# A six-block graph network on one core: two-column score matmuls, a layer norm finished one unit later, and both attention transposes copied by ScalarE

## The chip, the cores and the metric

One core of one Trainium2 chip. The metric is the device time of the kernel in microseconds (us), as the median of several executions; lower is better. Engines are named TensorE (PE in the profile), VectorE (DVE), ScalarE (ACT), GpSimd (POOL) and SyncE (SP, which issues all DMAs here).

## The reference, cut to what matters

There are 32 graphs of 256 nodes with 256 features, and one adjacency matrix for each graph. Six attention blocks follow one another; `W`, `a` and the slope differ from block to block.

```python
# blocks 0 and 5 ("projecting"): slope 0.1 / 0.2; block 5 keeps only the 16 largest weights of a row
h = x @ W
e = leaky_relu(h @ a1 + (h @ a2).T)          # e[i, j] = s[i] + d[j]
e = where(adj == 0, -1e9, e)
x = layernorm(x + elu(softmax(e) @ h))
# blocks 1 to 3 (feed-forward): three layers, mask = adj + eye, then an outer layernorm over all three
e = leaky_relu(x @ w_s + (x @ w_d).T + b)
h = layernorm(x + softmax(masked e) @ x) * g1 + beta1
x = layernorm(h + gelu(h @ W1 + b1) @ W2 + b2) * g2 + beta2
# block 4: slope 0.2, mask = adj + eye
x = layernorm(x + softmax(masked leaky_relu(x @ w_src + (x @ w_dst).T + b)) @ x)
```

For each node `i` a block needs one source score s[i] and, spread over all rows, the target score d[j] of every other node.

## The kernel before

The work unit is a pair of graphs (512 tokens, four tiles of 128 rows). There are 16 units for a block and 96 in all, numbered straight through, so that units 0 to 15 are block 0, units 16 to 63 the three feed-forward layers, 64 to 79 block 4 and 80 to 95 block 5. The state between blocks stays in SBUF (`state`), and DMAs carry a unit from it and back.

The order on every engine is written by hand. Step `k` works at the same time on three or four units: on `k` (block `cur`) the end of the unit, on `k+1` (`mid`) the softmax weights, their transpose and the mixing, on `k+2` (`front`) the scores, and on `k+3` the transpose of the input. `drive` unrolls the first and last steps of a block and loops over the others. Engines meet only at semaphores, and each engine takes its queue strictly in the order written.

For a unit `g` outside the feed-forward layers the pieces are these:

- `turn_x` transposes the unit's input on TensorE into the two banks `TR`, and ScalarE copies them to `xT` (`copy_xT`, L563).
- `target_scores` (L1168) multiplies `dst_rep`, the vector w_d repeated 128 times as the stationary operand, with `xT`, 512 columns wide, twice (one for each half of the features). The result in `d_bank` is d[j] spread over all 128 rows.
- `source_scores` (L1180) does eight matmuls with `xT` as the stationary operand and one moving column w_s each; the result is s, one column for a tile, in `s_bank`.
- `project` (L1197, blocks 0 and 5 only) computes the projected values into the banks `ACC`; ScalarE copies them to `values` (L651).
- `scores` on VectorE: the mask (L767 in blocks 0 and 5), the copy of s to `s_col` (L774), four tensor-tensor-reduces that add the mask to d and find each row's maximum (L785), and four small instructions (L791 to L799) that end in `exp_bias`.
- ScalarE: `exps_steep` (L535) and `exps_flat` (L540), four instructions each.
- `weights` on VectorE (L825, L847); in block 5 it also finds the 16th largest weight and removes those below it (L834 to L850).
- `turn_attn` (L1110) transposes the weights into `TR`; ScalarE copies the first half to `attnT` (L589) and, outside the feed-forward steps, VectorE the second (`copy_attnT`, L861). `mix` (L1134) multiplies.
- The end of a unit: in blocks 0 and 5 ELU on ScalarE (L547) and two wide additions on VectorE (L875, L899), in block 4 the residual (L912); then the layer norm: statistics (L707, L712, L715), 1/sqrt on GpSimd (L484), and `finish` (L721), which scales the unit with four VectorE instructions in the same step. Then SyncE stores it (L424 to L428).

In the feed-forward layers the scores of units 18 to 63 come from `row_sums` on VectorE (L814); `target_scores` then only spreads `d_sum` by four transposes (L1166), and ScalarE copies both halves of `attnT` (L589, L593) and applies the second layer norm (L601, bias `shift` from L1010). Each of these steps has 48 + 96 long matmuls besides. The order of TensorE outside the feed-forward steps is in these lines:

```python
target_scores(k, g2, cur, front, d_bank)
if front in PROJ:
    project(k, g2, front)
if front in (4, 5):
    source_scores(k, g2, cur, front, s_bank)
...
turn_attn(g)
if front in (0, 1):
    source_scores(k, g2, cur, front, s_bank)
mix(k, g, cur, mid, 0); turn_x(k + 3, front, g); mix(k, g, cur, mid, 1)
```

Of the kernel before, what the change touches and what calls it, by code (L numbers as in the profile page):

```python
# [11 lines left out]
P = 128  # L12
# [19 lines left out]
LAST = UNITS - PAIRS  # L32

# [5 lines left out]
def graph_stack(nc, x, adj, w0, a0_src, a0_dst, attn_w, attn_b, w1, b1, w2, b2, g1, beta1, g2, beta2,  # L39
# [7 lines left out]
    with ctx:  # L47
# [17 lines left out]
        dst_rep = sb("dst_rep", [P, 2, KT, P])  # L65
# [43 lines left out]
        shift = sb("shift", [P, T])  # L109

# [79 lines left out]
        shift_ready = sem("shift_ready")  # L190
        n_turned = sem("n_turned")
# [37 lines left out]
        def s_unit(g, b):  # L229

            low = g < ROW_FIRST if isinstance(g, int) else b == 0
            return g if low else g - (ROW_LAST - ROW_FIRST + 1)

# [42 lines left out]
        def _(sp):  # L276
# [36 lines left out]
            def load_mask(g, b):  # L313
                if known(g):
                    sp.wait_ge(max_ready, g)
                if b == 1 and isinstance(g, int):
# [44 lines left out]

            def load_edges(g, near):
# [6 lines left out]
            def step(k, par, prev, cur, mid, front):  # L369
# [22 lines left out]
                if k_is(k, 4 * PAIRS):  # L392
# [5 lines left out]
                      .then_inc(wproj_in, 16)  # L398
                if cur not in FFN and mid is not None:
# [6 lines left out]
                if front == 0:  # L406
                    sp.wait_ge(loops_made, k + 3)
                    sp.sem_inc(taken, 1)
                    sp.dma_start(edges[:, rows(k + 2), :], loop_mask[:, :, :]).then_inc(edges_saved, 16)
                if cur not in FFN and front not in FFN and front is not None:  # L410
                    load_edges(k + 3, front)
                if cur not in FFN and mid not in FFN:
                    load_front(k + 4, front)
                if cur is not None and cur not in FFN:

                    sp.wait_ge(normed[0], k + 1)
                    sp.sem_inc(taken, 1)
                    if k_is(k, FIRST_RAW):
                        sp.wait_ge(chunk_split, 4)
                        sp.sem_inc(taken, 1)  # L420
                    where = rows(k - cur * PAIRS)
                    src = y[:, par, :, :]
                    if cur == BLOCKS - 1:
                        sp.dma_start(out_t[:, where, :], src).then_inc(out_saved, 16)  # L424
                    else:
                        sp.dma_start(state[:, where, :], src).then_inc(y_saved, 16)
                    if cur == 0:
                        sp.dma_start(x_outer[:, where, :], src).then_inc(outer_saved, 16)  # L428
# [44 lines left out]
        def _(pool):  # L473
# [12 lines left out]
            def step(k, par, prev, cur, mid, front):  # L486
# [17 lines left out]
                if cur is not None and cur not in FFN:  # L504
                    rsqrt(0, k)
# [9 lines left out]
        def _(act_e):  # L515
# [35 lines left out]
            def copy_xT(g, near):  # L551
# [3 lines left out]
                for u in range(KT):  # L555
                    act_e.wait_ge(x_turned, 2 * s_unit(g, near) + u + 1)
                    if known(g) and u == 0:
                        act_e.wait_ge(scored, g)
                        if not by_rows(g - 1, before):
                            act_e.wait_ge(s_scored, s_unit(g - 1, before) + 1)  # L560
                        if before in PROJ:
                            act_e.wait_ge(projected, proj_unit(g - 1, before) + 1)
                    act_e.activation(xT[:, u, :], TR[u][:, :], ACT.Copy).then_inc(xT_ready, 1)  # L563

            def step(k, par, prev, cur, mid, front):
# [5 lines left out]
                if k_is(k, -2):  # L571
                    copy_xT(0, 0)
                if cur in PROJ:
# [4 lines left out]
                    if k_is(k, LAST):  # L578
                        act_e.wait_ge(y_saved, 16 * 2 * PAIRS)
                    elu_part(elu_r, ACT.Relu, elu_pos)  # L580
                    elu_part(elu_e, ACT.Exp, elu_exp)
                if cur in FFN and not inner:
                    for ft in range(4, FT - 1):
                        gelu(k, cur, ft)
                if mid is not None:
# [5 lines left out]
                    if inner:  # L591
                        act_e.wait_ge(attn_turned, 2 * g + 2)
                        act_e.activation(attnT[:, 1, :, :].rearrange("p a n -> p (a n)"), TR[1][:, :], ACT.Copy)\  # L593
                            .then_inc(attnT_d, 1)
# [22 lines left out]
                early = mid not in FFN and front is not None  # L617
                if early and cur not in FFN and front in (4, 5):
                    exps_steep(k + 2)
                    exps_flat(k + 2, front)  # L620
                if mid not in FFN:
                    copy_xT(k + 3, front)
                if early and not (cur not in FFN and front in (4, 5)):
                    exps_steep(k + 2)
                    if front != 0:
                        exps_flat(k + 2, front)
# [13 lines left out]
                if mid in FFN:  # L640
                    exps_steep(k + 2)
                    exps_flat(k + 2, front)
                if front in PROJ:
                    a = proj_unit(k + 2, front)
                    act_e.wait_ge(projected, a + 1)
                    if known(k + 2):
                        act_e.wait_ge(mixed, 2 * (k + 2))
                    if front == TOPK and isinstance(k, int):
                        act_e.wait_ge(outer_added, PAIRS)
                    for c in range(2):  # L650
                        act_e.activation(values[:, 2 * c:2 * c + 2, :].rearrange("p a n -> p (a n)"), ACC[c][:, :],  # L651
                                         ACT.Copy).then_inc(values_ready, 1)
                if front == 0:
# [6 lines left out]
        def _(dve):  # L660
# [14 lines left out]
            def prepare(b):  # L675
# [4 lines left out]
                if b >= 2:  # L680
                    dve.wait_ge(scored, (b - 1) * PAIRS)
                dve.tensor_scalar(dst_rep[:, b % 2, :, :], columns(b, 1).unsqueeze(2).to_broadcast([P, KT, P]),
                                  1.0 / BIG, None, ALU.mult).then_inc(prep_ready, 1)
# [74 lines left out]
            def scores(g, mid, s_bank, d_bank):  # L758
# [11 lines left out]
                else:  # L770
                    dve.wait_ge(s_scored, s_unit(g, mid) + 1)
                if known(g):
                    dve.wait_ge(bias_ready, g)
                dve.tensor_scalar(s_col[:, :], s_sum[:, :] if by_rows(g, mid) else s_bank[:, 0:T],  # L774
                                  score_b[:, mid:mid + 1], None, ALU.add).then_inc(s_ready, 1)
# [43 lines left out]
            def weights(g, mid):  # L819
# [9 lines left out]
                if mid == TOPK:  # L829

                    n = 3 * (g - LAST)
                    dve.sem_inc(taken, 1)
                    for t in range(T):
                        last = dve.max(top_a[:, t, :], attn[:, t, :])  # L834
                    last.then_inc(top_step, 1)
                    dve.wait_ge(top_step, n + 1)
                    dve.sem_inc(taken, 1)
                    for t in range(T):
                        last = dve.match_replace(masked[:, t, :], top_a[:, t, :], attn[:, t, :], -1.0)  # L839
                    last.then_inc(top_step, 1)  # L840
                    dve.wait_ge(top_step, n + 2)
                    dve.sem_inc(taken, 1)
# [474 lines left out]
```

## Time and profile before

| | |
|---|---|
| median of 3 runs (lowest, highest) | 2243.9 us (2242.26, 2247.66) |
| the profiled execution, its span | 2252.94 us, 2251.2 us |
| TensorE, VectorE, ScalarE, GpSimd busy | 90%, 84%, 58%, 10% |
| mean granted TensorE clock | 0.947 |

The span runs from the first to the last instruction. A row of the timeline gives start, length, engine, line, operation and tiles, and in brackets how long the engine was idle before it and what it had waited for. [...] TensorE's ends are modelled, so that starts are the safer reading there. [...]

### The profile page before, as it was taken

The numbers are of one execution on the slowest core, as the hardware profiler recorded it, in microseconds if no ns is written. First come the engines' busy times: TensorE is split into PE (matmuls) and PEld (weight loads), VectorE is DVE, ScalarE is ACT, GpSimd is POOL, SyncE is SP. The second block draws the span as 40 slices with busy tenths as digits, with TensorE's granted clock in tenths as the row PEclk, the third lists the DMA queues.
The fourth block names the chain that finished last, engine by engine and source line by source line (L and its number), as shares of the span: only waits on it lengthen the run. The fifth ranks groups of instructions, "written<-read, shape, count | busy, mean of one in ns | idle before, by whom it ended". The sixth has DMA issues, their size and how long they took to land. (4 is left out here: it accounts for less than half of the span.)

```text
span 2251.2 us, 39726 instructions
## 1 busy us (share of the span) xinstructions
PE 2032.2 (90%) x11697; PEld 1740.3 (77%) x11697; DVE 1901.8 (84%) x6489; ACT 1315.3 (58%) x2523; POOL 215.9 (10%) x184
## 2 busy tenths in 40 slices
PE   7999799999999999999999898899998887777774
PEld 6787698888888888888887787788786665655663
DVE  4888688888888888888889999999987766788887
ACT  3767476666666666777665566566554333344443
POOL 1111000000000000000000111111110000000000
PEclk8999799999999999999999999999998888888887
DMA  6666211111112211111122112121112444333332
GB/s 190 214 214 210 99 53 62 61 61 61 61 66 74 84 62 49 48 56 61 62 76 99 59 61 79 58 77 62 69 70 82 186 167 172 114 111 110 112 112 75
DMA packets 103031, 213.76 MB, mean 95 GB/s; under 512 B 7906, under 2 KB 65296, under 8 KB 102928
## 3 DMA queue, kind: packets, MB, share of 16 engines
q1 hardware_dynamic: 102928, 212.52, 26.3%
q8 instruction: 48, 0.79, 0.1%
q14 instruction: 55, 0.45, 0.1%
HBM read 52.06 MB, written 16.78 MB: 31 GB/s over the span
## 5 line engine op out<-in xcount | busy, mean ns | idle before, releaser
L525 ACT ACTIVATE act<-bank,vec 128x512 f32<-128x512 f32 x384 | 265.2, 691 | 385.2 <-PE bank L1085 287.5
L1098 PE MATMUL bank<-w_hi,act_hi 128*128 128x256 f32 x1536 | 449.0, 292 | 12.1 <-DVE act_lo L935 12.1
L1100 PE MATMUL bank<-w_lo,act_hi 128*128 128x256 f32 x1536 | 430.4, 280 | 0.0
L1101 PE MATMUL bank<-w_hi,act_lo 128*128 128x256 f32 x1536 | 430.2, 280 | 0.0
L484 POOL TENSOR_TENSOR rstd<-var_eps,neg_half 128x4 f32<-128x4 f32 x160 | 196.2, 1227 | 1908.5 <-DVE var_eps L715 1908.5
L1083 PE MATMUL bank<-h_hi,w_hi 128*128 128x512 f32 x768 | 320.7, 418 | 51.1 <-DVE y L912 40.7
L935 DVE TENSOR_TENSOR act_lo<-act,act_hi 128x512 fp32r<-128x512 f32 x384 | 256.4, 689 | 68.6 <-ACT act_hi L526 63.8
L1084 PE MATMUL bank<-h_lo,w_hi 128*128 128x512 f32 x768 | 309.6, 403 | 0.0
L1085 PE MATMUL bank<-h_hi,w_lo 128*128 128x512 f32 x768 | 309.0, 402 | 0.0
L1098 PEld LDWEIGHTS bank<-w_hi,act_hi 128*128 128x128 f32 x1536 | 289.5, 188 | 20.8 <-DVE act_lo L935 15.1
L1100 PEld LDWEIGHTS bank<-w_lo,act_hi 128*128 128x128 f32 x1536 | 289.3, 188 | 5.3
L1101 PEld LDWEIGHTS bank<-w_hi,act_lo 128*128 128x128 f32 x1536 | 289.4, 188 | 0.0
L526 ACT ACTIVATE act_hi<-bank,vec 128x512 fp32r<-128x512 f32 x384 | 265.4, 691 | 0.0
L535 ACT ACTIVATE attn<-masked,exp_bias 128x256 f32<-128x256 f32 x384 | 163.7, 498 | 166.5 <-DVE exp_bias L799 166.4
L707 DVE BATCH_NORM_STATS2 stats<-y 128x6 f32<-128x256 f32 x640 | 224.2, 413 | 2.3
L1083 PEld LDWEIGHTS bank<-h_hi,w_hi 128*128 128x128 f32 x768 | 147.5, 192 | 98.6 <-issue 59.6
L1134 PE MATMUL bank<-values,attnT 128*128 128x256 f32 x736 | 201.9, 424 | 12.1 <-ACT attnT L589 7.5
L1168 PE MATMUL bank<-xT,dst_rep 128*128 128x512 f32 x200 | 127.8, 774 | 79.4 <-ACT xT L563 70.8
L1134 PE MATMUL bank<-x_mix,attnT 128*128 128x256 f32 x800 | 185.1, 385 | 9.9 <-DMA x_mix<-state 9.6
L1134 PEld LDWEIGHTS bank<-values,attnT 128*128 128x128 f32 x736 | 148.6, 212 | 39.1 <-issue 11.7
L589 ACT ACTIVATE attnT<-bank 128x512 f32<-128x512 f32 x96 | 58.2, 606 | 206.0 <-PE bank L1110 206.0
L1085 PEld LDWEIGHTS bank<-h_hi,w_lo 128*128 128x128 f32 x768 | 147.8, 192 | 35.7
(92 smaller groups left out, 3514.5 us busy)
## 6 DMA issues: line engine op xcount, KB each, us to landing
x_front<-state SPq DMA_DIRECT2D x80, 512.0 KB, 3.3
x_mix<-state SPq DMA_DIRECT2D x80, 512.0 KB, 2.9
state<-y SPq DMA_DIRECT2D x64, 512.0 KB, 2.9
act<-in_adj_dram SPq DMA_DIRECT2D x32, 512.0 KB, 3.9
x_front<-in_x_dram SPq DMA_DIRECT2D x16, 512.0 KB, 4.4
x_mix<-in_x_dram SPq DMA_DIRECT2D x16, 512.0 KB, 3.9
x_outer<-y SPq DMA_DIRECT2D x16, 512.0 KB, 3.7
adj_mask<-edges SPq DMA_DIRECT2D x64, 128.0 KB, 2.0
```

Of the source, the lines that this page charges most:

```text
L484: pool.tensor_tensor(rstd[i][:, :], var_eps[i][:, :], neg_half[:, :], ALU.pow).then_inc(rstd_ready[i], 1)
L525: act_e.activation(act[:, ft % 2, :], HID[ft % 4][:, :], ACT.Gelu, bias=vec[:, c:c + 1])
L526: act_e.activation(act_hi[:, ft % 4, :], HID[ft % 4][:, :], ACT.Gelu, bias=vec[:, c:c + 1])\
L707: last = dve.bn_stats(stats[i][:, t, :], buf[:, t, :])
L935: dve.tensor_tensor(act_lo[:, ft % 4, :], act[:, ft % 2, :], act_hi[:, ft % 4, :].bitcast(F32), ALU.subtract).then_inc(act_split, 1)
L1083: pe.matmul(o, w1_hi[:, c, col], h_hi[:, c, :], start=(c == 0), stop=False)
L1084: pe.matmul(o, w1_hi[:, c, col], h_lo[:, c, :], start=False, stop=False)
L1085: last = pe.matmul(o, w1_lo[:, c, col], h_hi[:, c, :], start=False, stop=(c == KT - 1))
L1098: pe.matmul(o, act_hi[:, ft % 4, col], w2_hi[:, ft, :], start=(ft == 0 and t % 2 == 0), stop=False, skip_group_check=True)
L1100: pe.matmul(o, act_hi[:, ft % 4, col], w2_lo[:, ft, :], start=False, stop=False, skip_group_check=True)
L1101: last = pe.matmul(o, act_lo[:, ft % 4, col], w2_hi[:, ft, :], start=False, stop=(ft == FT - 1), skip_group_check=True)
L1134: last = pe.matmul(banks(cur, mid)[0][u][:, i * D:(i + 1) * D], attnT[:, u, j, i * P:(i + 1) * P], v[:, u * KT + j, :], start=(j == 0), st ...
```

## The change

- Every unit whose scores come from `xT` now gets them from `source_target`: eight matmuls with `xT` stationary and the two moving columns w_s and w_d (`sd_w`). VectorE copies the d column to `d_sum` and the s column to `s_col` (`take_scores`), and `spread_target` spreads `d_sum` by four transposes, as the feed-forward units did already. `dst_rep` and its 512-column matmuls are gone.
- In blocks 0, 4 and 5 a unit's layer norm is finished one step later (`finished_late`; not for units 15 and 95): in block 0 by VectorE with the same four instructions, in blocks 4 and 5 by ScalarE (`finish_late`) with a bias `shift0` that VectorE computes (`late_shift`). The store follows it, ahead of the other DMAs of the next step.
- `copy_attnT` is gone; ScalarE copies both halves in every step.
- The order of the steps outside the feed-forward layers changes on all engines. VectorE: `weights`, `take_scores`, the search for the 16th weight (`keep_top`), `scores`, and then the end of unit `k`. ScalarE: the values of the unit before, then the late finish, ELU, `attnT`, steep exponentials, `xT`, flat exponentials (in block 5 `xT` comes before `attnT`). TensorE: as in the last part of the diff. SyncE: the store first, `x_mix` last.
- `attn_ready` is given before the reciprocal in blocks 0 to 4.

```diff
@@ SyncE, step
+                if finished_late(k - 1, prev):
+                    store(k - 1, prev, 1 - par)
+                if cur not in FFN and mid not in FFN:
+                    load_front(k + 4, front)
+                if cur not in FFN and front not in FFN and front is not None:
+                    load_edges(k + 3, front)
...
                 if cur not in FFN and mid is not None:
...
                     load_x(k + 1, mid, x_mix, xm_in)
@@ ScalarE
+            def finish_late(g, par):
+                act_e.wait_ge(shift_made, g - AVG0 + 1)
+                for t in range(T):
+                    last = act_e.activation(y[:, par, t, :], y[:, par, t, :], ACT.Identity, bias=shift0[:, t:t + 1],
+                                            scale=rstd[0][:, t:t + 1])
+                last.then_inc(normed[0], 1)
...
+                if mid in PROJ:
+                    copy_values(g, mid)
+                if prev in (4, 5) and finished_late(k - 1, prev):
+                    finish_late(k - 1, 1 - par)
                 if cur in PROJ:
...
                     elu_part(elu_r, ACT.Relu, elu_pos)
                     elu_part(elu_e, ACT.Exp, elu_exp)
...
+                if mid == TOPK:
+                    copy_xT(k + 3, front)
                 if mid is not None:
...
-                    if inner:
-                        act_e.wait_ge(attn_turned, 2 * g + 2)
-                        act_e.activation(attnT[:, 1, :, :]..., TR[1][:, :], ACT.Copy).then_inc(attnT_d, 1)
+                    act_e.wait_ge(attn_turned, 2 * g + 2)
+                    act_e.activation(attnT[:, 1, :, :]..., TR[1][:, :], ACT.Copy).then_inc(attnT_d, 1)
...
+                if mid not in FFN and front is not None:
                     exps_steep(k + 2)
+                if mid not in FFN and mid != TOPK:
+                    copy_xT(k + 3, front)
+                if mid not in FFN and front is not None:
                     exps_flat(k + 2, front)
@@ VectorE
+            def take_scores(g, b, s_bank):
+                dve.wait_ge(s_scored, s_unit(g, b) + 1)
+                if known(g):
+                    dve.wait_ge(scored, g)
+                    dve.wait_ge(bias_ready, g)
+                dve.tensor_copy(d_sum[:, :], s_bank[:, 1:2 * T:2]).then_inc(d_made, 1)
+                dve.tensor_scalar(s_col[:, :], s_bank[:, 0:2 * T:2], score_b[:, b:b + 1], None, ALU.add)\
+                    .then_inc(s_ready, 1)
...
+            def late_shift(g):
+                dve.wait_ge(rstd_ready[0], g + 1)
+                dve.wait_ge(normed[0], g)
+                dve.scalar_tensor_tensor(out=shift0[:, :], in0=mean_var[0][:, :, 0], scalar=-1.0, in1=rstd[0][:, :],
+                                         op0=ALU.mult, op1=ALU.mult).then_inc(shift_made, 1)
...
+                if prev in (4, 5) and finished_late(k - 1, prev):
+                    late_shift(k - 1)
+                if cur not in FFN and front is not None:
+                    take_scores(k + 2, front, s_bank)
+                if mid == TOPK:
+                    keep_top(k + 1)
+                if mid not in FFN and front is not None and cur not in FFN:
+                    scores(k + 2, front, d_bank)
+                if prev == 0 and finished_late(k - 1, prev):
+                    finish(0, k - 1, y[:, 1 - par, :, :])
...
                 if cur in PROJ:
                     elu_first(k, cur)
+                if cur is not None and cur not in FFN:
                     residual(k, par, prev, cur)
+                    moments_of_y(k, par)
+                    if not finished_late(k, cur):
...
+                        finish(0, k, y[:, par, :, :])
...
-                if mid is not None and not inner:
-                    copy_attnT(k + 1)
@@ TensorE
+            def source_target(k, g, cur, front, bank):
+                pe.wait_ge(xT_ready, 2 * (s_unit(g, front) + 1))
...
+                for t in range(T):
+                    for c in range(KT):
+                        last = pe.matmul(bank[:, 2 * t:2 * t + 2], xT[:, c, t * P:(t + 1) * P], sd_w[:, front % 2, c, :],
+                                         start=(c == 0), stop=(c == KT - 1))
+                last.then_inc(s_scored, 1)
...
+            def spread_target(k, g, cur, front, bank):
...
+                    pe.wait_ge(d_made, s_unit(g, front) + 1)
...
+                for t in range(T):
                     last = pe.transpose(bank[:, t * P:(t + 1) * P], d_sum[:, t:t + 1].to_broadcast([P, P]), ident[:, :])
-                    last = pe.matmul(bank[:, :], dst_rep[:, front % 2, c, :], xT[:, c, :], start=(c == 0),
-                                     stop=(c == KT - 1))
...
@@ TensorE, step outside the feed-forward layers
+                        source_target(k, g2, cur, front, s_bank)
+                        spread_target(k, g2, cur, front, d_bank)
...
+                    if mid == TOPK:
+                        if front is not None:
+                            project(k, g2, front)
+                        turn_x(k + 3, front, k)
+                        if not (isinstance(k, int) and k + 3 >= UNITS):
+                            pe.wait_ge(xT_ready, 2 * (s_unit(k + 3, front) + 1))
                         turn_attn(g)
+                    else:
+                        if mid is not None:
+                            turn_attn(g)
+                        if front in PROJ:
+                            project(k, g2, front)
+                        if mid not in FFN:
+                            turn_x(k + 3, front, None if mid is None else g)
                     if mid is not None:
                         mix(k, g, cur, mid, 0)
                         mix(k, g, cur, mid, 1)
```

## Rows read from the trace of the kernel before

**Rows 1.** The page: busy time by engine.

```profile
PE 2032.2 (90%) x11697; PEld 1740.3 (77%) x11697; DVE 1901.8 (84%) x6489; ACT 1315.3 (58%) x2523; POOL 215.9 (10%) x184
```

**Rows 2.** Windows: length, busy us by engine, granted clock, DMA share, GB/s.

```profile
65.00:219.00 154.00, 152.20 (x819) 122.82 (x819) 130.65 (x482) 104.68 (x252) 25.03 (x24) 0.99 0.66 215
...
261.00:1700.00 1439.00, 1376.11 (x8531) 1225.56 (x8530) 1269.78 (x4119) 947.59 (x1662) 143.59 (x108) 0.99 0.18 65
...
1755.00:1915.00 160.00, 131.95 (x635) 101.00 (x636) 112.57 (x499) 58.40 (x132) 12.08 (x12) 0.87 0.45 175
...
1972.00:2218.00 246.00, 195.52 (x887) 150.47 (x886) 216.99 (x784) 113.48 (x273) 13.08 (x13) 0.86 0.31 109
```

**Rows 3.** Line 791 (one a unit), blocks 0, 4, 5: first, last start.

```profile
L791 DVE TENSOR_TENSOR z_max<-s_col,row_max x13: 161/163/165, 65.4 to 219.1; 128x4 f32<-128x4 f32 x13
...
L791 DVE TENSOR_TENSOR z_max<-s_col,row_max x13: 161/161/164, 1755.9 to 1914.9; 128x4 f32<-128x4 f32 x13
...
L791 DVE TENSOR_TENSOR z_max<-s_col,row_max x14: 161/162/164, 1972.3 to 2217.7; 128x4 f32<-128x4 f32 x14
```

**Rows 4.** Timeline of a step of block 0.

```profile
99.86 1.59 PE L1180 MATMUL bank<-wa,xT 128*128 128x1 f32 x13
...
101.49 0.22 DVE L774 TENSOR_SCALAR s_col<-bank,score_b 128x4 f32<-128x4 f32 x1
...
105.72 1.88 PE L1168 MATMUL bank<-xT,dst_rep 128*128 128x512 f32 x4
...
107.54 3.69 PE L1197 MATMUL bank<-w_proj,xT 128*128 128x256 f32 x16
108.45 1.38 DVE L721 TENSOR_SCALAR y<-y,mean_var,rstd 128x256 f32<-128x256 f32 x4 [1.14 <-POOL rstd L484]
```

**Rows 5.** Timeline of a step of block 4.

```profile
1800.33 1.84 PE L1180 MATMUL bank<-vec,xT 128*128 128x1 f32 x16
...
1803.87 0.41 DVE L785 CUSTOM_DVE_ANT_0 masked<-bank,adj_mask 128x256 f32<-128x256 f32 x1
...
1805.84 0.15 DVE L799 SCALAR_TENSOR_TENSOR exp_bias<-s_col,m_col 128x4 f32<-128x4 f32 x1
...
1806.11 1.71 ACT L535 ACTIVATE attn<-masked,exp_bias 128x256 f32<-128x256 f32 x4 [2.81 <-DVE exp_bias L799]
...
1809.31 1.05 ACT L563 ACTIVATE xT<-bank 128x512 f32<-128x512 f32 x2
...
1810.50 3.03 PE L1168 MATMUL bank<-xT,dst_rep 128*128 128x512 f32 x4 [2.49 <-ACT xT L563]
1810.52 0.42 DVE L825 SCALAR_TENSOR_TENSOR attn<-attn,masked 128x256 f32<-128x256 f32 x1
...
1812.02 0.18 DVE L847 RECIPROCAL inv_sum<-row_sum 128x4 f32<-128x4 f32 x1
```

**Rows 6.** Timeline of block 4, TensorE alone, over a change of its clock.

```profile
1813.32 3.41 PE L1180 MATMUL bank<-vec,xT 128*128 128x1 f32 x16
...
1825.95 1.55 PE L1168 MATMUL bank<-xT,dst_rep 128*128 128x512 f32 x3 [1.40 <-ACT xT L563]
```

**Rows 7.** Timeline of a step of block 5.

```profile
2044.97 0.69 DVE L861 COPY attnT<-bank 128x512 f32<-128x512 f32 x1 [0.38 <-PE bank L1110]
...
2050.58 0.17 DVE L715 TENSOR_SCALAR var_eps<-mean_var 128x4 f32<-128x4 f32 x1
...
2053.17 0.16 DVE L868 COPY inv_late<-inv_sum 128x4 f32<-128x4 f32 x1
...
2053.21 3.39 PE L1168 MATMUL bank<-xT,dst_rep 128*128 128x512 f32 x4 [3.37 <-ACT xT L563]
```

**Rows 8.** Timeline, feed-forward layers: spread by transposes, norm by ScalarE.

```profile
286.39 0.60 PE L1166 MATMUL bank<-ident,d_sum 128*128 128x128 f32 x4
...
651.88 2.08 ACT L601 ACTIVATE y<-y,shift,rstd 128x256 f32<-128x256 f32 x4 [0.50 <-DVE shift L1010]
```

**Rows 9.** DMA issues in block 0: size, median us to landing.

```profile
act<-in_adj_dram SPq DMA_DIRECT2D x12, 512.0 KB, 4.0
```

More of the change, by code:

```diff
@@ L360, in save_layer, with store @@
                     .then_inc(y2_saved, 16)
+            def store(g, b, par):
+                sp.wait_ge(normed[0], g + 1)
+                sp.sem_inc(taken, 1)
+                if k_is(g, FIRST_RAW):
+                    sp.wait_ge(chunk_split, 4)
+                    sp.sem_inc(taken, 1)
+                where = rows(g - b * PAIRS)
+                src = y[:, par, :, :]
+                if b == BLOCKS - 1:
+                    sp.dma_start(out_t[:, where, :], src).then_inc(out_saved, 16)
+                else:
+                    sp.dma_start(state[:, where, :], src).then_inc(y_saved, 16)
+                if b == 0:
+                    sp.dma_start(x_outer[:, where, :], src).then_inc(outer_saved, 16)
             def load_edges(g, near):
@@ L398, in step @@
                       .then_inc(wproj_in, 16)
+                if finished_late(k - 1, prev):
[4 more added lines that the diff above has]
+                    load_edges(k + 3, front)
+                if front == 0:
+                    sp.wait_ge(loops_made, k + 3)
+                    sp.sem_inc(taken, 1)
+                    sp.dma_start(edges[:, rows(k + 2), :], loop_mask[:, :, :]).then_inc(edges_saved, 16)
                 if cur not in FFN and mid is not None:
@@ L405, in step @@
                     load_x(k + 1, mid, x_mix, xm_in)
[L406 to L428, printed above, removed]
+                if cur is not None and cur not in FFN and not finished_late(k, cur):
+                    store(k, cur, par)
                 if prev in FFN and cur not in FFN:
@@ L828, in weights @@
                 dve.wait_ge(weights_made, g + 1)
[L829 to L842, printed above, removed]
-                    for t in range(T):
-                        last = dve.max(top_b[:, t, :], masked[:, t, :])
-                    last.then_inc(top_step, 1)
-                    dve.wait_ge(top_step, n + 3)
@@ L1018, in step @@
                         scale_shift_x(f1, prev - 1)
-                early = mid not in FFN and front is not None
-                if early and cur not in FFN:
-                    scores(k + 2, front, s_bank, d_bank)
-                if cur == 0:
-                    residual(k, par, prev, cur)
-                if cur is not None and cur not in FFN:
-                    moments_of_y(k, par)
-                    finish(0, k, y[:, par, :, :])
                 if mid in FFN:
@@ L1035, in step @@
                     split_act(k, 5)
+                if inner and not by_rows(k + 2, front):
+                    take_scores(k + 2, front, s_bank)
                 if mid in FFN:
@@ L1040, in step @@
                     split_act(k, 7)
+                if cur in FFN and not inner:
+                    take_scores(k + 2, front, s_bank)
                 if last_unit:
@@ L1054, in step @@
                 if cur in FFN and not inner:
-                    scores(k + 2, front, s_bank, d_bank)
+                    scores(k + 2, front, d_bank)
             drive(dve, step)
@@ L1228, in step @@
                     down(k, 5)
+                    if not by_rows(g2, front):
+                        spread_target(k, g2, cur, front, d_bank)
                 elif cur in FFN:
```

162 lines of the change are left out of this document (75 added, 87 removed).

## The prediction

> **What bounds the kernel now.** I read the page first: TensorE is busy 90% and VectorE 84% of the span, ScalarE far less [rows 1]. These are averages over parts with different limits, so the next view is the busy time by stretch [rows 2], and with it the period of a unit, from the one instruction that runs once a unit [rows 3]. Four stretches matter.
>
> The feed-forward layers take 1439 of 2251 us, at full clock, with TensorE busy 96% [rows 2]. Their steps keep the same instructions in the same order: scores from row sums, spread by transposes, both halves copied by ScalarE. Only the semaphore for the weights comes one reciprocal earlier, and TensorE asks for it behind other matmuls. I cost this stretch at nothing. So everything must come from the remaining third.
>
> Block 0: (219.1 - 65.4) / 12 = 12.81 us a unit [rows 3]. TensorE is busy 152.2 of 154 us at clock 0.99: it is the bound. VectorE is close behind; it stands 1.14 us before `finish`, waiting for GpSimd's 1/sqrt [rows 4].
>
> Block 4: (1914.9 - 1755.9) / 12 = 13.25 us [rows 3], no engine full: TensorE 132, VectorE 113, ScalarE 58 of 160 us [rows 2]. It is bound by a ring of waits. The maximum leads to `exp_bias`, ScalarE makes both exponentials and then copies `xT`, TensorE has stood idle 2.49 us for that copy when it starts the 512-column scores [rows 5], and then come the source scores and the transpose of the weights, before VectorE may copy its half of `attnT` and begin the next `scores`.
>
> Block 5: (2217.7 - 1972.3) / 13 = 18.88 us [rows 3]. VectorE is busy 217 of 246 us and has hardly an avoidable gap but the wait for 1/sqrt: from the end of L715 (2050.75) to L868 (2053.17) the wait and `finish` take 2.42 us [rows 7].
>
> **The change, part by part.** *Scores.* In block 0 the 512-column pair goes out: from its start to the start of the projection 107.54 - 105.72 = 1.82 us [rows 4]. The second moving column costs nothing I can see: sixteen records take 1.84 us with one column, 0.115 us apart, and that is already the cost of loading weights [rows 5]. Bound: 0 to 0.1 us. Spreading by four transposes shows 0.60 us of busy time including the tail of the last one, about 0.4 us until the next matmul may start [rows 8]; I take 0.4. New is a round trip with nothing between on TensorE: end of the source matmuls (99.86 + 1.59 = 101.45) to VectorE at 101.49, 0.04 us; the copy of a column, 0.22 us [rows 4]; and back, taken from VectorE to ScalarE, 1805.99 to 1806.11, 0.12 us [rows 5]. Together 0.4 us, if VectorE stands ready. Bound above: it arrives late by the length of `weights`, 1.7 us (1810.52 to 1812.20) [rows 5]. Behind the waiting spread are the transpose of the weights, the projection and `mix`.
>
> *Block 0.* TensorE: 12.81 - 1.82 + 0.4 + 0.4 = 11.8 us. VectorE's period loses the 1.14 us wait and the 0.69 us copy and gains 0.22: at most 12.81 - 1.14 - 0.69 + 0.22 = 11.2, so it comes just in time. ScalarE has 104.7 / 12 = 8.7 us a unit [rows 2] and one copy more, 0.6: 9.3. SyncE now issues state, `x_outer`, `x_front`, the adjacency and `x_mix` in one bunch after the late `finish`. The adjacency has landed after 4.0 us with neighbours on the queues [rows 9]; it is issued some 5 us after its mask step and needed 11.8 us after it: 2 to 3 us to spare, less if the two stores stay ahead of it. I cost it at nothing, above at 0.6 us a unit. Gain 1.0 x 12 = 12 us; bounds 0 (VectorE late, or the DMA) and 17 (11.4 us, TensorE's own short gaps gone).
>
> *Block 4.* The new ring: from `exp_bias` 0.12 us to ScalarE, steep, `xT`, flat 1806.11 to 1810.36, together 4.4; `weights` and reciprocal 1.7; `late_shift` about 0.25; the column copy with its waits 0.4; to TensorE and the spread 0.7; maxima and the four small ones 1803.87 to 1805.99, 2.1 [rows 5]. Sum 9.55. VectorE's extra wait instructions are not in it; I take 9.9 us. [...] ScalarE's: shift, then `finish_late`, 2.08 us for the same form [rows 8], two copies of 0.6, and it is free 3.3 us after the shift, where `exp_bias` comes 0.4 + 0.7 + 2.1 = 3.2 us after it: level. [...]
>
> [...] I take 0.9, bounds 0 and 1.7: 10.8 us. Gain 2.45 x 12 = 29 us, bounds 20 and 40.
>
> [...]
>
> *Block 5.* VectorE: 18.88 - 2.42 (wait and `finish`) - 0.61 (`attnT`) [rows 7] + 0.22 (second column) + 0.25 (shift) + 0.1 (waits) = 16.4 us. ScalarE: 113.5 / 13 + 2.08 + 0.6 = 11.4 us: it has room. TensorE: 195.5 / 13 = 15.0, less 2.6 for the clock (28% of 18.88 at half), less 1.8, plus 0.6: 11.2 us. [...] For what it doesn't cover 0.2: 16.6 us. Gain 2.3 x 13 = 30 us, bounds 19 (TensorE late by a further 0.8) and 35.
>
> *The joints* between the stretches hold two steps of block 0's kind, two of block 4's and three of block 5's: 2 + 5 + 7 = 14 us, bounds 6 and 17. In the tail, the ELU of the last unit stands behind the late finish of the one before where it stood behind VectorE's: 0.
>
> **Sum.** 12 + 29 + 30 + 14 = 85 us. The profiled execution took 2253 us, 9 more than the median; so 2168 beside it and **2159 us** as a median.
>
> **The rivals.** A, the forecast: all three gains as worked out. Chance 0.55.
>
> B, hand-overs eat part of it: in block 0 VectorE reaches `take_scores` late and TensorE waits (gain 0), and in block 4 `finish_late` stands on the ring in front of `attnT` and the exponentials, which makes 12 us (gain 15). [...] Against it: VectorE has 0.6 us a unit to spare in block 0. 15 + 30 + 10 = 55: 2189 us. Chance 0.22.
>
> C, more: TensorE's slow stretches leave the ring of block 4 (9.9 us), block 0 runs at 11.4, block 5 at 16.2. 17 + 40 + 35 + 16 = 108: 2136 us. For it: the ring hardly touches TensorE any more. [...] Chance 0.16.
>
> [...] Chance 0.03.
>
> E, the change doesn't do what it says: waits of SyncE put in a new order (store first) hold up a load for the next step, and each step waits as long as before: 2244 us. Against it: each load is issued 4 us or more ahead of its use by the sums above. Chance 0.04.
>
> **How the numbers follow.** The range goes from below C (2130) to above B (2192): 8 in 10 with the edges of A's bounds, and leaves out D and E. A difference under 0.3%, 6.7 us, could not be told from no change. Faster 0.94 (A, B, C and a little), same 0.03 (most of E), slower 0.03 (D).
>
> **What would show it.** The period of L791's successor: 11.8, 10.8 and 16.6 us, and 29 to 33 in the layers as before. The wait of `finish` for 1/sqrt gone. TensorE waiting about 0.4 us for the column copy in block 0. In block 4 ScalarE going from the second `attnT` copy into the exponentials with a gap under 0.3 us. The granted clock between 0.80 and 0.90 in blocks 4 and 5. Wrong would make it: a wait of `adj_mask` for its DMA in block 0, a clock under 0.8, or a changed period in the feed-forward layers, where 0.1 us a unit is already 5 us.

## The result and the profile after

The changed kernel takes 2187.8 us as a median of four runs (2187.1 to 2189.1), the kernel before 2245.8 us beside it (2242.3 to 2255.8): ratio 0.973, 95% interval 0.970 to 0.976. It is faster by 58 us, inside the range of the forecast (2130 to 2192), and 29 us short of its 2159. One of the ten executions of one kernel below (every norm finished at once) took 4849.7 us where the others took 2232.2 to 2240.1, and nothing is read from it.

The windows of the changed kernel, for blocks 0, 4 and 5 (columns as in [rows 2]):

```profile
65.00:222.00 157.00, 148.02 (x820) 133.74 (x819) 124.10 (x481) 113.73 (x266) 26.09 (x24) 0.89 0.62 211
1759.00:1889.00 130.00, 99.02 (x624) 86.86 (x624) 94.31 (x460) 89.56 (x193) 12.08 (x12) 0.97 0.52 207
1936.00:2152.00 216.00, 169.06 (x884) 145.31 (x883) 198.51 (x750) 147.38 (x338) 14.47 (x13) 0.90 0.34 122
```

And the instruction that runs once a unit, now line 822, in the same blocks, which answers to [rows 3]:

```profile
L822 DVE TENSOR_TENSOR z_max<-s_col,row_max x13: 161/162/164, 65.1 to 222.3; 128x4 f32<-128x4 f32 x13
L822 DVE TENSOR_TENSOR z_max<-s_col,row_max x13: 161/164/164, 1759.6 to 1889.1; 128x4 f32<-128x4 f32 x13
L822 DVE TENSOR_TENSOR z_max<-s_col,row_max x14: 161/163/164, 1936.5 to 2151.2; 128x4 f32<-128x4 f32 x14
```

| us a unit | before | forecast | after |
|---|---|---|---|
| block 0 | 12.81 | 11.8 | 13.10 |
| block 4 | 13.25 | 10.8 | 10.79 |
| block 5 | 18.88 | 16.6 | 16.51 |

So the two later blocks take what was forecast, and block 0 is not faster but slightly slower. The clock rose in blocks 4 and 5 (0.87 to 0.97, 0.86 to 0.90) and fell in block 0 (0.99 to 0.89), where VectorE now waits for a transfer. These are means of a window: at any one time the traces show 1.00, called full clock here, or 0.50. Here are the longest waits of block 0 in the changed kernel (who waited, for whom, us in total, times, longest):

```profile
DVE adj_mask L801 <- DMA act<-in_adj_dram: 16.6, 12, 2.7
ACT attn L555 <- DVE exp_bias L830: 16.0, 11, 2.7
ACT values L591 <- PE bank L1174: 13.5, 12, 1.3
PEld bank L1220 <- DVE d_sum L788: 10.0, 12, 2.0
PE bank L1220 <- DVE d_sum L788: 9.0, 12, 1.9
```

The first line is new: 16.6 / 12 = 1.4 us a unit. The view of the transfers in block 0 gives one part of the reason: the adjacency, which had landed after 4.0 us [rows 9], takes 6.0.

```profile
x_outer<-y SPq DMA_DIRECT2D x12, 512.0 KB, 4.3
act<-in_adj_dram SPq DMA_DIRECT2D x12, 512.0 KB, 6.0
x_front<-in_x_dram SPq DMA_DIRECT2D x11, 512.0 KB, 5.2
```

SyncE's own timeline in one such step shows the bunch. Two stores and `x_front` are ahead of the adjacency, all issued within 2.1 us, and the issue of the adjacency alone takes 1.08 us:

```profile
146.17 0.50 SPq L387 DMA_DIRECT2D state<-y  x1
146.76 0.54 SPq L389 DMA_DIRECT2D x_outer<-y  x1
147.72 0.39 SPq L352 DMA_DIRECT2D x_front<-in_x_dram  x1
148.30 1.08 SPq L342 DMA_DIRECT2D act<-in_adj_dram  x1
```

It was issued at 148.30, and the mask that needs it starts at 154.46, in the timeline of that step below. The other part is that the load goes out later. Before the change it was issued 3.0 us after the start of a mask:

```profile
100.71 0.68 DVE L767 TENSOR_SCALAR adj_mask<-act 128x1024 int8<-128x1024 int32 x1
...
103.73 0.39 SPq L329 DMA_DIRECT2D act<-in_adj_dram  x1
```

Now the stores ahead of it wait for the late finish, and the late finish stands behind the scores, which need the mask:

```profile
141.62 0.69 DVE L801 TENSOR_SCALAR adj_mask<-act 128x1024 int8<-128x1024 int32 x1 [0.91 <-DMA act<-in_adj_dram]
...
144.59 1.38 DVE L745 TENSOR_SCALAR y<-y,mean_var,rstd 128x256 f32<-128x256 f32 x4
```

From 141.62 to 148.30 are 6.7 us; over the twelve units of block 0 it is 6.4 to 8.6 us, 7.1 in the mean. From the issue to the next mask are 6.0 us in the mean. The sum is the unit, 13.1 us: from mask to late finish, stores, load and the next mask runs a ring that holds block 0.

TensorE, which has finished the two-column matmuls, waits 1.68 us for the column copy, since VectorE comes late out of the step before, which the mask had held up. The eight two-column matmuls are sixteen records there (x16), the four transposes are four (x4):

```profile
149.78 1.84 PE L1205 MATMUL bank<-sd_w,xT 128*128 128x2 f32 x16
...
153.09 0.16 DVE L788 COPY d_sum<-bank 128x4 f32<-128x4 f32 x1
...
153.31 1.11 PE L1220 MATMUL bank<-ident,d_sum 128*128 128x128 f32 x4 [1.68 <-DVE d_sum L788]
...
154.46 0.69 DVE L801 TENSOR_SCALAR adj_mask<-act 128x1024 int8<-128x1024 int32 x1 [1.09 <-DMA act<-in_adj_dram]
```

### The profile page after: what moved, and what is told of

It is laid out like the page before. It is cut to its first block and busy times, and to the rows that moved or that the text cites. A ratio compares the mean times of both kernels' runs of the same rounds, so it can differ in the third digit from the quotient of the medians.

```text
span 2185.2 us, 40030 instructions
## 1 busy us (share of the span) xinstructions
PE 1950.9 (89%) x11697; PEld 1733.9 (79%) x11697; DVE 1844.3 (84%) x6399; ACT 1408.8 (64%) x2696; POOL 219.4 (10%) x184
## 5 line engine op out<-in xcount | busy, mean ns | idle before, releaser
L1174 PE MATMUL bank<-values,attnT 128*128 128x256 f32 x736 | 180.5, 401 | 26.9 <-issue 11.4
L1174 PE MATMUL bank<-x_mix,attnT 128*128 128x256 f32 x800 | 185.8, 386 | 10.8 <-DMA x_mix<-state 10.5
L856 DVE SCALAR_TENSOR_TENSOR attn<-attn,masked 128x256 f32<-128x256 f32 x384 | 140.3, 422 | 46.7 <-ACT masked L560 46.5
L1174 PEld LDWEIGHTS bank<-x_mix,attnT 128*128 128x128 f32 x800 | 151.8, 194 | 31.1 <-DMA x_mix<-state 11.0
```

The source lines that it names most:

```text
L1174: last = pe.matmul(banks(cur, mid)[0][u][:, i * D:(i + 1) * D], attnT[:, u, j, i * P:(i + 1) * P], v[:, u * KT + j, :], start=(j == 0), st ...
```

## The experiments

Each kernel was timed in three rounds beside the kernel before, on the same chip; ratios are to that. The kernel before moved between medians of 2243.0 and 2254.6 us from chip to chip, and its single runs between 2236.9 and 2259.6. A changed kernel's own runs lay within 1 to 5 us of each other, within 8 in two cases. The changed kernel was timed on one chip only, so a difference of a few us between two changed kernels is taken as real only where the units in the traces show it too. Block 0 of the changed kernel also moves by itself: it took 13.10 us a unit there and 12.74 and 12.88 in two kernels whose edits leave it alone (two sets of banks, late finish by VectorE).

**The adjacency first.** In block 0 SyncE issues it at the head of the step.

```diff
+                if cur == 0 and front == 0:
+                    load_edges(k + 3, front)
                 if finished_late(k - 1, prev):
                     store(k - 1, prev, 1 - par)
```

> The changed kernel (2187.8 us), but in block 0 SyncE issues the load of the adjacency first in the step, ahead of the late store. Theory: block 0 stays at 13.1 us a unit because the adjacency lands late behind the two stores and x_front (the mask waits 1.4 us a unit for it); with it gone the unit takes 11.8 us, as forecast: about 2188 - 14 x 1.3 = 2170 us, and no wait of adj_mask on its DMA. Rival: the hand-over of the d column and the lower clock hold block 0; the mask's wait only hides them. Then the unit stays at 12.7 to 13.1 us and the time at 2183 to 2188.

Measured: 2179.2 us, ratio 0.969 (0.966 to 0.973). The wait of the mask is gone and block 0 goes from 13.10 to (211.5 - 64.7) / 12 = 12.23 us a unit. That is 0.87 of the 1.3 us a unit, and 9 of the 18 us, that the theory wanted: the result lies between the theory and its rival. The units take either 11.2 or 12.9 us. The window of block 0 in this run:

```profile
65.00:211.00 146.00, 142.87 (x814) 128.86 (x813) 122.81 (x476) 110.81 (x263) 25.80 (x24) 0.92 0.68 226
```

TensorE is busy 98% of it and still gets only 0.92 of its clock. The timeline of TensorE there, over one of the slow stretches:

```profile
156.97 1.84 PE L1207 MATMUL bank<-sd_w,xT 128*128 128x2 f32 x16
159.07 0.65 PE L1222 MATMUL bank<-ident,d_sum 128*128 128x128 f32 x4 [0.26 <-DVE d_sum L790]
159.56 1.62 PE L1152 MATMUL bank<-ident,attn 128*128 128x128 f32 x8
160.97 4.33 PE L1238 MATMUL bank<-w_proj,xT 128*128 128x256 f32 x14
```

The clock goes to 0.50 within the transposes of the weights (1.62 us for eight records, 1.04 at full clock; 0.50 over 161.00:163.00), behind the two-column matmuls, a wait of 0.26 us and the spread. No longer wait stands in front of it. The unit before has the same rows and the same wait, and its clock stays at 1.00, so these rows alone don't settle when it falls:

```profile
145.73 1.84 PE L1207 MATMUL bank<-sd_w,xT 128*128 128x2 f32 x16
147.83 0.65 PE L1222 MATMUL bank<-ident,d_sum 128*128 128x128 f32 x4 [0.26 <-DVE d_sum L790]
148.31 1.04 PE L1152 MATMUL bank<-ident,attn 128*128 128x128 f32 x8
```

**The 512-column target scores put back**, in the changed kernel and in the one with the adjacency first. The two-column matmuls stay for the source scores, their second column unused; the wide matmuls replace the column copy, the wait for it and the spread.

```diff
-                for t in range(T):
+                for t in range(T if by_rows(g, front) else 0):
                     last = pe.transpose(bank[:, t * P:(t + 1) * P], d_sum[:, t:t + 1].to_broadcast([P, P]), ident[:, :])
+                for c in range(0 if by_rows(g, front) else KT):
+                    last = pe.matmul(bank[:, :], dst_rep[:, front % 2, c, :], xT[:, c, :], start=(c == 0), stop=(c == KT - 1))
```

> The changed kernel with the 512-column target scores put back in place of the column copy and the spread by transposes (the two-column matmul stays, its second column isn't used). TensorE then does 1.82 - 0.4 - 0.4 = 1.0 us more a unit. Theory: only block 4 has TensorE on its ring, 10.55 + 1.0 = 11.5 us a unit and 16 us in all; block 0 waits for the adjacency and block 5 for VectorE, so they stay within 0.2 us a unit: 2204 us, 2200 to 2210. Rival: the two-column scores are what the gain comes from in all three blocks: 1.0 x 48, 2236 us.

> The adjacency first in block 0, and the 512-column target scores put back in all blocks. [...] Block 4 as in the run with wide target scores, 12.5 us: 2206 - 14 x 0.7 = 2196 us. Rival: the slow clock in block 0 comes from waiting, not from the narrow matmuls; the clock stays near 0.92 and the unit is at 13.0 us or above: 2206 us or more.

Measured: 2206.0 us (ratio 0.981) and 2198.8 us (0.977). Against 2187.8 and 2179.2 the new target scores are worth 18 and 20 us, nearly all of it in block 4 (12.50 and 12.24 us a unit for 10.79 and 10.90). With the adjacency first the windows of block 0 and the unit's line of the second kernel read:

```profile
66.00:212.00 146.00, 146.00 (x818) 123.44 (x817) 123.02 (x469) 112.74 (x265) 26.30 (x24) 1.00 0.68 226
...
L828 DVE TENSOR_TENSOR z_max<-s_col,row_max x13: 161/161/164, 66.2 to 212.2; 128x4 f32<-128x4 f32 x13
```

(212.2 - 66.2) / 12 = 12.17 us at clock 1.00 with the wide matmuls, 12.23 us at clock 0.92 with the copy and the spread. That is the 0.7 us a unit of the expected sum: with the wide target scores alone block 0 took (223.0 - 68.2) / 12 = 12.90 us. At full clock TensorE saves 0.9 us a unit (11.24 for 12.16), and the slow units take it back. Block 4 had been expected at 11.5 us in the first of the two; it took (1909.6 - 1759.6) / 12 = 12.5, for its clock fell as well (0.97 to 0.91). That the sum came out right (2206 for 2204) is in part luck: the twelve units of block 4 alone cost 20.5 us where all sixteen had been put at 16, block 0 took 0.2 us a unit less, which is within what it moves by itself, and the profiled execution lay 3 us above the median.

**The two-column matmuls between the halves of the mixing**, for units 5 to 15 of block 0, with the adjacency first.

```diff
                         mix(k, g, cur, mid, 0)
+                        if scored_early(k, cur):
+                            source_target(k, k + 3, cur, front, s_bank)
                         mix(k, g, cur, mid, 1)
```

> As the run with the adjacency first (2179.2 us), and in block 0 TensorE does the two-column matmuls of the next unit between the two halves of the mixing (11 of 16 units) instead of right ahead of the spread, so that the round trip for the column lies behind the second half. [...] Theory: the slow stretches follow on the run of narrow work (two-column matmuls, wait, spread, transposes); broken up by the mixing it doesn't bring them, the clock goes to 0.98 or more and the unit to 11.2 us: 2179 - 11 x 1.0 = 2168 us. Rival: it is the amount of narrow work in a unit and not its place; clock 0.92 and 12.0 to 12.3 us, 2176 to 2180 us.

Measured: 2170.5 us, ratio 0.965 (0.958 to 0.971). The window of block 0 and its unit:

```profile
65.00:203.00 138.00, 135.67 (x816) 118.32 (x815) 123.39 (x477) 106.74 (x258) 25.05 (x24) 0.99 0.72 239
...
L824 DVE TENSOR_TENSOR z_max<-s_col,row_max x13: 161/162/520, 64.9 to 203.7; 128x4 f32<-128x4 f32 x13
```

(203.7 - 64.9) / 12 = 11.57 us at clock 0.99. The same instructions in the same number, in another order, are granted 0.99 where they had 0.92. The forecast's 11.8 us a unit is reached, and passed. The theory's clock came and its 11.2 us did not: units of 11.26 and 11.72 us alternate, and why wasn't looked into. Nor does the run tell what kept the clock up, since the edit does two things: it breaks up the run of narrow work, and it takes away the wait of 0.26 us ahead of the spread (as the wide matmuls do). The idle time as a whole hardly differs, 0.19 us a unit for 0.26.

**Two sets of banks for the mixing in block 4** (ten of its sixteen steps).

```diff
-                        pe.wait_ge(y_ready, g)
+                        pe.wait_ge(y_ready, g - 1 if cur == 4 and not isinstance(k, int) else g)
...
+            return ACC if cur == 4 and not isinstance(k, int) and par == 0 else banks(cur, mid)[0]
```

> The changed kernel, but in the looped steps of block 4 (10 of 16) the mixing of odd units goes to the two banks that the projection uses elsewhere, so that a unit's mixing needn't wait until VectorE has read the unit before. Theory: the ring of block 4 goes through that wait: exp_bias, residual 1.8, mix 3.5, source and target 1.9, column copy and spread 1.1, maxima 2.1 make the 10.55 us; without it the ring of the forecast holds, 9.9 us: 2188 - 10 x 0.65 = 2181 us. Rival: ScalarE's late finish ahead of the attnT copies holds the ring, and it stays at 10.4 to 10.6 us and 2187 us.

Measured: 2181.1 us, ratio 0.970 (0.967 to 0.974), as expected. It rests on these lines of the changed kernel's timeline, one unit of block 4:

```profile
1845.45 1.06 PE L1190 MATMUL bank<-ident,x_front 128*128 128x128 f32 x8 [0.83 <-ACT attnT L633]
1845.96 0.15 DVE L830 SCALAR_TENSOR_TENSOR exp_bias<-s_col,m_col 128x4 f32<-128x4 f32 x1
...
1846.27 1.66 DVE L943 SCALAR_TENSOR_TENSOR y<-bank,inv_late,x_mix 128x256 f32<-128x256 f32 x4 [0.16 <-issue]
...
1848.04 3.69 PE L1174 MATMUL bank<-values,attnT 128*128 128x256 f32 x16 [1.52 <-issue]
...
1851.56 1.84 PE L1205 MATMUL bank<-sd_w,xT 128*128 128x2 f32 x16
...
1853.44 0.16 DVE L788 COPY d_sum<-bank 128x4 f32<-128x4 f32 x1 [0.85 <-PE bank L1205]
...
1853.66 0.65 PE L1220 MATMUL bank<-ident,d_sum 128*128 128x128 f32 x4 [0.25 <-DVE d_sum L788]
...
1854.54 0.42 DVE L816 CUSTOM_DVE_ANT_0 masked<-bank,adj_mask 128x256 f32<-128x256 f32 x1 [0.81 <-PE bank L1220]
```

VectorE ends `exp_bias` at 1846.11, and the residual, which the change put behind it, ends at 1847.93. TensorE, idle for 1.52 us, starts the mixing at 1848.04, since it may not overwrite the banks that the residual reads. (The profile puts this wait down to "issue" in seven of the twelve units and to VectorE's `y`, the residual, in five; the experiment settles it.) Before the change the residual stood ahead of the scores (L785 at 1803.87 [rows 5]):

```profile
1800.52 1.66 DVE L912 SCALAR_TENSOR_TENSOR y<-bank,inv_late,x_mix 128x256 f32<-128x256 f32 x4 [0.31 <-issue]
```

From the mixing on each waits for the other in turn, up to `exp_bias` of the next unit, 10.56 us later. With two sets of banks most units take 9.7 to 10.1 us, and three of twelve 11.3 to 11.4, with TensorE at a low clock for a stretch (0.52 over 1774.50:1781.30); mean (1880.2 - 1756.4) / 12 = 10.32. The granted clock of block 4 falls from 0.97 to 0.89. VectorE now waits for the second exponentials before `weights`, as the forecast's ring has it:

```profile
1791.26 1.70 ACT L564 ACTIVATE masked<-masked,exp_bias 128x256 f32<-128x256 f32 x4
1792.99 0.43 DVE L860 SCALAR_TENSOR_TENSOR attn<-attn,masked 128x256 f32<-128x256 f32 x1 [0.35 <-ACT masked L564]
```

**Both of these, all three, and a fourth edit**, the two-column matmuls between the halves in block 4 too.

> The adjacency first in block 0 and two sets of mixing banks in block 4. Theory: both gains add, 2188 - 18 - 7 = 2163 us. Rival: neither was the limit, 2183 to 2188 us.

> Adjacency first, two sets of mixing banks in block 4 and the two-column matmuls between the halves of the mixing in block 0. Theory: the gains add: 2171.4 - 11 = 2160 us. Rival: 2169 to 2172 us, as without the last one.

> As the run with all three (2165.3 us), and the two-column matmuls stand between the halves of the mixing in block 4 too (units 68 to 78). [...] Theory: in block 4 the slow stretches come from waiting, which the move doesn't shorten (xT is ready only 0.8 us after the first half of the mixing, so a wait moves there): clock 0.87 to 0.91, 10.2 to 10.5 us a unit, 2164 to 2168 us. Rival: as in block 0 it is the run of narrow work; clock 0.97 and 9.9 us, 2165 - 11 x 0.4 = 2161 us.

Measured: 2171.4 us (ratio 0.966), 2165.3 (0.962, 0.956 to 0.969) and 2165.3 (0.961, 0.957 to 0.965). The first two gains add: 9 and 7 us alone, 16 together. The kernel with both misses its expected time by 8 us, because that counted 18 us for the adjacency. The one with all three misses it by 5, because the moved matmuls gave 6 us where 11 were counted (9 on top of the adjacency alone). In the last run block 4 took 10.24 us a unit for 10.32, as the theory had it, at a clock of 0.94 for 0.89, which lies between the theory's 0.91 and the rival's 0.97. There the move raises the clock and hardly the speed. Three small edits beat the changed kernel by 22 us.

**Every norm finished at once**, as before the change: `finished_late` returns False.

> The changed kernel, but every unit's norm is finished in its own step by VectorE, as before; everything else stays. Theory: block 5 is VectorE's, so it takes 1.12 us of wait and 1.38 us of finish, less 0.2 for the shift, 2.3 us a unit: 16.6 to 18.9, 37 us in 16 units. In block 4 the finish stands between the moments and the weights of the next step: VectorE's own round is 10.5 - 0.9 of slack + 2.5 = 12.1 us, + 1.5 x 15 = 23 us. Block 0 gets its stores later and so the adjacency earlier, but VectorE needs 11.2 + 1.1 = 12.3 us: - 0.8 x 14 = -11 us. Sum 2188 + 37 + 23 - 11 = 2237 us. Rival: the late finish isn't what brings the gain, and the time stays below 2210 us.

Measured: 2236.1 us, ratio 0.996 (0.993 to 0.998). Block 5 takes 18.68 us a unit, 2.17 more, and block 4 11.86, 1.07 more. So the changed kernel without its late finish is 48 us slower, 28 of them (13 x 2.17) in the 13 regular units of block 5. Block 0 didn't get the 11 us it was expected to; it has 13.18 us a unit at clock 0.88.

**The late finish by VectorE instead of ScalarE** in blocks 4 and 5.

```diff
-                if prev == 0 and finished_late(k - 1, prev):
+                if prev in (0, 4, 5) and finished_late(k - 1, prev):
                     finish(0, k - 1, y[:, 1 - par, :, :])
```

> The changed kernel, but in blocks 4 and 5 VectorE does the late finish, as in block 0, after the scores, and ScalarE none. Theory: block 5 is bound by VectorE and gets 1.29 - 0.2 = 1.1 us a unit more, 17 us; in block 4 the ring runs through the residual, ahead of which the finish now stands: + 1.3 us a unit, 20 us: 2225 us. Rival: ScalarE's late finish, 2.1 us ahead of the attnT copies, holds block 4; without it block 4 goes to 10 us and the whole to 2188 + 17 - 8 = 2197 us.

Measured: 2242.4 us, ratio 0.999 (0.997 to 1.001), 17 us more than the theory. Block 5 is as expected, 17.58 us (+1.07). Block 4 takes 13.68 us, 2.9 more where 1.3 were expected. The finish stands ahead of the residual, TensorE waits for both, and its clock goes from 0.97 to 0.73. The window of block 4 and the wait in its timeline:

```profile
1761.00:1925.00 164.00, 132.58 (x624) 112.40 (x624) 106.02 (x491) 64.96 (x144) 13.08 (x12) 0.73 0.41 163
...
1816.77 1.38 DVE L743 TENSOR_SCALAR y<-y,mean_var,rstd 128x256 f32<-128x256 f32 x4
...
1818.06 1.65 DVE L941 SCALAR_TENSOR_TENSOR y<-bank,inv_late,x_mix 128x256 f32<-128x256 f32 x4
...
1819.81 2.46 PE L1170 MATMUL bank<-values,attnT 128*128 128x256 f32 x7 [2.56 <-issue]
```

**The second half of `attnT` by VectorE** outside the feed-forward steps, after the scores.

> The changed kernel, but outside the feed-forward steps VectorE copies the second half of attnT, after the scores. Theory: block 5 takes 0.6 us more of VectorE, 10 us; in block 4 the copy is later than ScalarE's (it has to wait for the scores, some 1.5 us), and the input's transposes and the mixing wait for it, but mixing waits for the residual anyway, which the copy pushes back by 0.65: + 0.65 x 15 = 10 us; block 0 is hidden behind the adjacency: 2208 us. Rival: the ScalarE copy is too slow where it stands, and giving one back costs nothing or gains: 2188 us or less.

Measured: 2213.9 us, ratio 0.985 (0.981 to 0.990), 6 us more than expected. Block 5 took 17.10 us (+0.59, as expected) and block 4 11.69 (+0.90, expected 0.65), with units of 10.9 and 12.6 us and a clock of 0.92. The three parts, each taken out alone, cost 18 (target scores), 48 (late finish) and 26 us (copy), 92 together where the whole change gave 58. So they are not shares of the 58. The new order of the steps, which came with them, is undone by no run, and what it is worth by itself stays open.

## Why the prediction was right, and where its size was off

**The bound and the untouched stretch**: right. The feed-forward layers took 1398.2 us before and 1400.5 after, from unit 18 to unit 64, under the 0.1 us a unit that the forecast named as a sign against it.

**Block 5**: right in mechanism and size, 16.51 us for 16.6. VectorE's sum of instructions held, and the two reverse edits priced its terms at 2.17 us (forecast 2.42 less 0.25 for the shift) and 0.59 us (0.61). No run shows the 0.2 us that the forecast adds for what isn't covered: in block 5 of the changed kernel no wait of VectorE for a matmul is among its waits, and the unit took 16.51 us at a clock of 0.90.

**Block 4**: the number was right by luck, 10.79 us for 10.8, since the ring was the wrong one. The working had 9.9 us for the ring through the exponentials and 0.9 for the clock. No run shows that 0.9, or its bound of 1.7, as it was counted; it was the author's estimate. What the trace before the change shows is the same sixteen source records in 1.84 us at a granted clock of 1.00 [rows 5] and in 3.41 us at 0.50 [rows 6], the second behind an idle time of 2.49 us and the wide scores. In the changed kernel the clock cost almost nothing (0.97; one unit in twelve took 12.22 us), and a ring that the prediction doesn't name held the block at 10.56: mixing waits until the residual has been read out of its banks, and the change put the residual behind the scores. Two sets of banks uncovered the forecast's ring, 9.7 to 10.1 us, and with it slow stretches that cost 0.4 us a unit.

**Block 0**: the step that failed is the one that costs the new order of the transfers "at nothing, above at 0.6 us a unit". The mask waited 1.4 us a unit for the adjacency, and the prediction had named that very wait as what would make it wrong. Both terms were too small. That the load is "issued some 5 us after its mask step" came out as 7.1 us in the mean, because the late finish alone ends 4.4 us after the mask starts (141.62 to 145.97) and three issues follow it. The landing was taken from [rows 9], 4.0 us, although the change puts two stores and a load ahead of it; queued so it measured 6.0. That makes 13.1 where the forecast had 9 and 2 to 3 us to spare.

A second term was missing: the clock of block 0 was taken as it stood, 0.99. It fell to 0.89, and with the adjacency early it was still 0.92, which cost 1.0 us a unit (12.23 for the 11.24 of its units at full clock). A third erred the other way: those 11.24 us show that TensorE's own sum, 11.8, was 0.6 too high. What goes with the fall is two-column matmuls, wait, spread and transposes in one piece; which of them brings it wasn't taken apart. The clock was costed for blocks 4 and 5 and not for block 0. In block 4 a longer wait did go with a lower clock (2.56 us and 0.73 in the run with the late finish by VectorE, 1.52 us and 0.97 in the changed kernel); in block 0 with the adjacency first it was 0.92 with TensorE busy 142.9 of 146 us.

**The sum**: the span fell by 66.0 us. Block 0 gave -3.5 for +12, block 4 29.5 for 29, block 5 30.7 for 30 and the joints 12 for 14 (10 of it between blocks 4 and 5, 2 at the other two); the feed-forward layers lost 2, hardly by chance, since every kernel with the change took 1399.9 to 1402.2 us there. That leaves 19 us, of which block 0 is 15.5. The other 10 of the 29 us are nearly all the starting point: the profiled execution before lay 7 to 9 us over its median, and the one after on it (2188.1 for 2187.8), so a difference of profiles doesn't carry over to the medians.

**The rivals**: B's total (2189 us) is almost the measured one, but not its mechanism. Its lost gain in block 0 came, for another reason; nothing was lost in block 4, and in block 0 VectorE is late for the column (1.68 us above) mostly because the adjacency is late: with the adjacency first, TensorE's wait for it in block 0 fell from 9.0 us in total to 3.1. C's slow stretches did leave block 4 (0.97), but its time didn't come, since the longer ring held it; without that ring (two sets of banks) the clock was 0.89. E's mechanism, a load held up behind a store that goes first, is what happened in block 0; in blocks 4 and 5 no wait for a transfer is among the longest. D, a kernel slower than before, didn't come. What a low clock goes with is seen in the run with the late finish by VectorE, where block 4 had a clock of 0.73 and took 13.68 us a unit, against 13.25 before the change.

**The other signs**: the wait for 1/sqrt is gone. TensorE waited 9.0 / 12 = 0.75 us for the column copy in block 0 where 0.4 was named. In block 4 ScalarE stood 10.8 / 12 = 0.9 us ahead of the exponentials, not under 0.3, and the clock, 0.97, left the 0.80 to 0.90 that was named. ScalarE's wait is the sign that the ring ran elsewhere.

## What to carry to other kernels

When a step is moved, follow its transfers through the queue, from the instruction that releases the first of them: here the same load took 3.7, 4.0 or 6.0 us to land with different transfers ahead of it, and its issue moved by 4 us. For every step that is put later, ask not only who waits for its result but who waits for the buffer that it reads. And where TensorE is the bound, check after a cut in its work whether the clock is still the same: in block 0, with the adjacency first, a different order of the same matmuls, which also hid a short wait, was worth 0.7 us of 12.2 (clock 0.92 to 0.99).

## What the runs showed of the hardware

In block 0 with the adjacency first, TensorE's clock fell with hardly any idle time before it. TensorE was busy 142.9 of 146 us and was granted 0.92; the clock went to 0.50 behind two-column matmuls, a wait of 0.26 us and the spread, in seven of the twelve units. With 512-column matmuls in place of the wait and the spread, and the two-column ones still there, it stayed at 1.00; with the two-column matmuls between wide ones, and no wait, it was 0.99. So in block 0 the two-column matmuls alone didn't bring the fall. What does, the narrow work in one piece or the short wait within it, wasn't taken apart.

In block 0 the fourth issue of a bunch on SyncE's queue took longer. In the changed kernel the adjacency's took 0.67 to 1.19 us in the nine units of block 0 where the two stores, `x_front` and it came in close order, and 0.37 to 0.52 us in the three where `x_front` came later. In all nine it ended 3.2 us after the first store's issue had begun. With the adjacency issued 3.6 us ahead of the stores, `edges` stands fourth: it took 1.02 to 1.14 us in the five close bunches, ending 3.2 us after the first again, and in the seven others 0.49 to 0.53, once 1.08. The same 512 KB load landed after 6.0 us behind the bunch, after 4.0 before the change and after 3.7 ahead of the bunch.
